# Attention scores as four products of 64 rows by 64 columns of the array, instead of two of 64 rows by 128

## The chip, the cores and the metric

The kernel runs on one core of one Trainium2 chip. The metric is device time in microseconds. Time before: 1213.56 us, the median of three runs (1212.7 to 1218.08). A core has TensorE (PE; its weight loads are listed apart, as PEld), VectorE (DVE), ScalarE (ACT), GpSimd (POOL) and SyncE (SP), which run side by side and wait for each other by semaphores.

## The reference, cut to what matters

One decoder layer on x of shape (2, 1024, 256), all in float32: causal self attention with 16 heads of 64 (rotary angles on q and k), cross attention to 77 context rows with 16 heads of 16, and a mixture of 64 experts of which each token takes 4. The change touches the two products below.

```python
q, k = (apply_rope(q), apply_rope(k))                     # (2, 16, 1024, 64)
dots = jnp.einsum('bhid,bhjd->bhij', q, k) * scale        # self attention
dots = jnp.where(causal, neg, dots)
attn = jax.nn.softmax(dots, axis=-1)
out = jnp.einsum('bhij,bhjd->bhid', attn, v)
...
scores = jnp.einsum('bhqd,bhkd->bhqk', Q, K) * scale      # cross attention, 1024 x 77
scores = jnp.where(attn_mask[:, None, :, :], -jnp.inf, scores)
```

## The kernel before, in words

The self attention goes by pairs of heads, 8 pairs in each of the 2 sequences, 16 bodies in all. The two heads of a pair lie on partitions 0 to 63 and 64 to 127 of `qk`, so a product over 64 features uses half of the rows of TensorE's array, and the two heads (`hh` = 0 and 1) use the two halves. `scores(PB, u, k)` makes the scores of query tile k (128 rows) of both heads against the keys up to the diagonal, (k + 1) x 128 columns in pieces of at most 512, each into a bank of its own; then a product in bfloat16 of `ident_b` and `causal_b` adds the mask on the diagonal (L592). There are 8 calls in a body, 128 in all. Widths of the pieces: 128, 256, 384, 512 for k = 0 to 3, and 512 + 128, 512 + 256, 512 + 384, 512 + 512 for k = 4 to 7. In the profile each float32 product appears as two weight loads and two matmul records.

After a call VectorE takes the negated maximum of each row (L1382), ScalarE the exponentials with their sums (`probs`, L1047), TensorE transposes the probabilities (`transposes`, L611), ScalarE (L1055) or VectorE (L1389) moves them to `pt`, and `values` (L626) multiplies them with v: 128 rows by 64 columns of the array, the two heads on the two halves of the columns. VectorE multiplies with the inverse sums (L1401), which reach it by DMA. Between these stand the projections of the next pair (L550, L556) and its rotation (VectorE L1374 to L1376, GpSimd L476). The order on TensorE is written out by hand: scores 2, scores 3, 4, 5, values 0, 6, 7, then 0 and 1 of the next pair, values 1, with transposes and projections between them. `scores` waits for the rotation (k = 0 and 4) and, for k = 0 and k >= 2, for the exponentials that free its bank (`s_exp`).

In the cross attention `head_scores(U)` (32 calls) multiplies `qT`, 64 partitions (4 heads) by 128 queries, with the block-diagonal `kblk` of 4 x 77 = 308 columns, for the two halves j of the partitions (L807), and adds the mask (L810). `probs_T` transposes (L821; its waits stand at L818 and L819), `head_out` (L840, and L940 for the last chunk, 256 columns at a time) makes the outputs and the sums with 77 rows by 32 columns of the array, on four strips of columns (g = 0 to 3).

`apart(eng)` (L309) is `eng.sem_inc(s_apart, 1)`: an increment of a semaphore that nobody waits for. Placed between a wait and an instruction, it takes the wait on itself. Before the change VectorE, GpSimd and SyncE use it, TensorE doesn't.

Of the kernel before, what the change touches and what calls it, by code (L numbers as in the profile page):

```python
# [27 lines left out]
P = 128  # L28
# [7 lines left out]
SK = 77  # L36
# [72 lines left out]
def build_program(nc, t):  # L109
    ctx = ExitStack()  # L110
    with ctx:
# [3 lines left out]
        def sb_in(c, name, shape, dt=F32):  # L115
            return c.enter_context(nc.sbuf_tensor(name, shape, dt))

        ps = [ctx.enter_context(nc.psum_tensor(f"bank{i}", [P, HALF], F32)) for i in range(4, 8)]
        sc = ctx.enter_context(nc.psum_tensor("scores", [P, 4, HALF], F32))
# [20 lines left out]
        qk = sb_in(m1, "qk", [P, 2, 2, SEQ])  # L140
# [74 lines left out]
        kblk = sb_in(m2, "kblk", [P, BATCH, KT, HEADS // 2, SK])  # L215
        qT = sb_in(m2, "qT", [P, 2, KT, HALF])
# [90 lines left out]
        def apart(eng):  # L307

            eng.sem_inc(s_apart, 1)  # L309
# [18 lines left out]
        def score_bank(k, hh, c):  # L328

            return 2 * hh + (k % 2 if k < 4 else c // HALF)  # L330
# [213 lines left out]
        def _(pe):  # L544
# [26 lines left out]
            def scores(PB, u, k, behind=True):  # L571

                if k in (0, 4):
                    if isinstance(PB, int) and PB == 0 and k == 0:
                        pe.wait_ge(s_rot, MOVES)
                    else:
                        pe.wait_ge(s_rot, PB * (4 * MOVES) - 2 * MOVES + MOVES * (2 if k == 0 else 4))
                    pe.wait_ge(s_first, 1 if k == 0 else 2)
                if k == 0 and behind:
                    pe.wait_ge(s_exp, PB * UNITS)  # L580
                elif k >= 2:
                    pe.wait_ge(s_exp, PB * UNITS + 2 * (k - (2 if k < 4 else 1)) + 2)
                for c in range(0, (k + 1) * P, HALF):
                    w = min(HALF, (k + 1) * P - c)
                    diag = c <= k * P < c + HALF
                    for hh in range(2):
                        rows = slice(64 * hh, 64 * (hh + 1))
                        last = pe.matmul(sc[:, score_bank(k, hh, c), 0:w], qk[rows, u, 0, k * P:(k + 1) * P], qk[rows, u, 1, c:c + w],  # L588
                                         start=True, stop=not diag)
                    if diag:  # L590
                        for hh in range(2):
                            last = pe.matmul(sc[:, score_bank(k, hh, c), w - P:w], ident_b[:], causal_b[:], start=False, stop=True)  # L592
                last.then_inc(s_s, 1)
# [105 lines left out]
            for b in range(BATCH):  # L699
                def body(PB, pair, pair2, u, use, nxt, nxt2, first):  # L700
                    seq = b + 1 if first else b
                    turn = nxt2 and isinstance(pair, int) and not first and b < BATCH - 1
                    scores(PB, u, 2)
                    transposes(PB, 0, 0)
                    transposes(PB, 0, 1)
                    scores(PB, u, 3)
                    transposes(PB, 1, 0)
                    transposes(PB, 1, 1)
                    if nxt:
                        proj(PB + 1, 1 - u, 0, seq)  # L710
                    transposes(PB, 3, 0)
                    transposes(PB, 2, 0)
                    scores(PB, u, 4)
                    transposes(PB, 2, 1)
                    if nxt:
# [78 lines left out]
            def head_scores(U):  # L794

                k, u = divmod(U, UX)
                i, m = u // 2, u % 2
                q0 = P * i
                if U >= 2:
                    pe.wait_ge(s_sub, U - 1)  # L800
                if u < 2:
                    pe.wait_ge(s_qd, KT * k + m + 1)
                    if U % (2 * UX) == 0:
                        pe.wait_ge(s_kvd, k // 2 + 1)
                for j in range(2):
                    rows = slice(64 * j, 64 * (j + 1))
                    pe.matmul(sc[:, 2 * m + j, 0:4 * SK], qT[rows, k % 2, m, q0:q0 + P],  # L807
                              kblk[rows, k // 2, m, 4 * j:4 * j + 4, :].rearrange("p h s -> p (h s)"), start=True, stop=False)
                for j in range(2):
                    last = pe.matmul(sc[:, 2 * m + j, 0:4 * SK], ident_b[:],  # L810
                                     mbias[:, k // 2, CHUNK * (k % 2) + i, :].unsqueeze(1).to_broadcast([P, 4, SK]),
                                     start=False, stop=True)
                last.then_inc(s_sx, 1)
# [90 lines left out]
            for slot in range(UNITS_X):  # L904
                back = slot - LAG
                if back >= 0:
                    probs_T(back, 0)
                head_scores(slot)
                if back >= 0:
                    probs_T(back, 1)  # L910
                if (k := chunk_at(slot, 2 * UX + 6)) is not None:
                    bases(k)
                if (k := chunk_at(slot, 2 * UX)) is not None:
                    ln2_T(k, [ob[:], pj[:]])
                if (k := chunk_at(slot, 2 * UX + 3)) is not None:
                    logits(k)
                for m in range(KT):
                    if (k := chunk_at(slot, UX + 1 + m)) is not None:
                        head_out(k, m)
                if (k := chunk_at(slot, -5)) is not None and k >= 1:  # L920
                    ln1_T(k, ps[2:4])
                if (k := chunk_at(slot, -4)) is not None and k >= 1:
                    queries(k)
                if slot == UX - 3:
                    keys_values(1, ob[:, 0:KT * SK], pj[0:SK, 0:DIM])
                if (k := chunk_at(slot, 2 * UX + 5)) is not None:
                    counts_and_ranks(k)
                if (k := chunk_at(slot, UX + 5)) is not None:
                    project(k)
# [1008 lines left out]
```

## Time and profile before

| | |
|---|---|
| median of 3 runs | 1213.56 us (1212.7 to 1218.08) |
| the profiled execution | 1214.5 us, its span 1212.7 us |
| TensorE matmul | 1032.3 us busy, 85%, 6080 records |
| TensorE weight loads | 639.7 us, 53% |
| VectorE, ScalarE, GpSimd | 704.0, 584.7, 533.7 us (58%, 48%, 44%) |
| mean granted TensorE clock | 0.924 |
| chain that ended last | PE 62%, DVE 15%, issue 7%, ACT 6% |

How to read it: the span goes from the first to the last instruction. Ends of matmuls are modelled and matmuls overlap, so the start of one group against the start of the next says more than a sum of durations. In the chain, "issue" is time in which the engine waited for nothing that the profile shows. The self attention takes from about 24 to 364 us (first sequence) and from 408 to 723 us (second), the cross attention from about 767 to 935 us.

### The profile page before, as it was taken

The numbers are of one execution on the slowest core, as the hardware profiler recorded it, in microseconds if no ns is written. First come the engines' busy times: TensorE is split into PE (matmuls) and PEld (weight loads), VectorE is DVE, ScalarE is ACT, GpSimd is POOL, SyncE is SP. The second block draws the span as 40 slices with busy tenths as digits, with TensorE's granted clock in tenths as the row PEclk, the third lists the DMA queues.
The fourth block names the chain that finished last, engine by engine and source line by source line (L and its number), as shares of the span: only waits on it lengthen the run. The fifth ranks groups of instructions, "written<-read, shape, count | busy, mean of one in ns | idle before, by whom it ended". The sixth has DMA issues, their size and how long they took to land.

```text
span 1212.7 us, 20304 instructions
## 1 busy us (share of the span) xinstructions
PE 1032.3 (85%) x6080; PEld 639.7 (53%) x6080; DVE 704.0 (58%) x1581; ACT 584.7 (48%) x1337; POOL 533.7 (44%) x470
## 2 busy tenths in 40 slices
PE   7899999997899799999999889788988619998930
PEld 4455555553554356555555545434545408887830
DVE  7755575558351656655576424665567725666638
ACT  1555655554451356555565541455555305665620
POOL 3544664455160156544664200001023775777750
PEclk9899999999899899999999989888889758999975
DMA  6021202120120221221201130070011665655527
GB/s 216 23 63 50 59 28 66 45 66 23 45 63 5 70 67 28 61 66 44 66 22 54 54 114 27 0 315 0 1 36 37 273 219 170 183 172 181 138 88 272
DMA packets 80387, 106.46 MB, mean 88 GB/s; under 512 B 12780, under 2 KB 70970, under 8 KB 79681
## 3 DMA queue, kind: packets, MB, share of 16 engines
q1 hardware_dynamic: 68800, 86.44, 22.3%
q0 software_dynamic: 9216, 17.08, 4.0%
q10 hardware_dynamic: 2304, 2.10, 0.5%
q8 instruction: 36, 0.59, 0.2%
q14 instruction: 31, 0.25, 0.1%
HBM read 84.19 MB, written 46.01 MB: 107 GB/s over the span
## 4 chain that ended last, share of the span: by engine, by line
PE 62%; DVE 15%; issue 7%; ACT 6%; DMA 4%; POOL 4%; SPq 1%; DVEq 0%; POOLq 0%; ACTq 0%
PE scores L588 12%; PE bank L626 10%; PE bank L611 8%; PE bank L556 5%; PE bank L550 4%; PE scores L760 4%; DVE nmax L1382 3%; DMA yg<-ysb,dest 3%; PE scores L1022 3%; DVE x L1854 2%; POOL xs L515 2%; PE scores L1012 2%; PE scores L592 2%; PE bank L821 2%; PE bank L840 2%
## 5 line engine op out<-in xcount | busy, mean ns | idle before, releaser
L476 POOL TENSOR_TENSOR qk<-t 32x512 f32<-32x512 f32 x248 | 314.4, 1268 | 330.9 <-DVE t L1376 288.1
L1055 ACT ACTIVATE pt<-bank 128x512 f32<-128x512 f32 (+3 forms) x320 | 148.2, 505 | 202.3 <-PE bank L611 201.9
L1382 DVE TENSOR_REDUCE nmax<-scores 128x1 f32<-128x128 f32 (+7 forms) x256 | 183.3, 753 | 99.3 <-PE scores L592 98.4
L1047 ACT ACTIVATE probs<-scores,nmax 128x128 f32<-128x128 f32 (+7 forms) x256 | 188.0, 742 | 77.6 <-DVE nmax L1382 75.3
L588 PE MATMUL scores<-qk 64*128 64x512 f32 (+3 forms) x768 | 164.2, 533 | 24.1 <-ACT probs L1047 13.6
L611 PE MATMUL bank<-ident,probs 128*128 128x128 f32 x1152 | 169.0, 279 | 16.6 <-DVE pt L1389 9.8
L611 PEld LDWEIGHTS bank<-ident,probs 128*128 128x128 f32 x1152 | 130.4, 143 | 59.6 <-issue 30.4
L537 POOL DMA_INDIRECT yg<-ysb,dest x128 | 126.1, 985 | 48.5 <-issue 27.1
L626 PE MATMUL bank<-pt,v 128*64 128x512 f32 (+3 forms) x768 | 132.8, 495 | 0.2 <-ACT pt L1055 0.2
L550 PE MATMUL bank<-xT,wbuf 128*128 128x512 f32 x256 | 120.2, 593 | 1.4 <-DVE xT L1491 1.4
L588 PEld LDWEIGHTS scores<-qk 64*128 64x128 f32 x768 | 64.9, 190 | 78.0 <-issue 47.6
L626 PEld LDWEIGHTS bank<-pt,v 128*64 128x64 f32 x768 | 52.7, 138 | 76.4 <-issue 67.9
L1022 PE MATMUL scores<-vals,hT 128*128 x256 | 80.7, 397 | 9.3 <-DVE hT L1818 8.6
L515 POOL DMA_INDIRECT xs<-x,slots x64 | 62.3, 973 | 50.0 <-DVE slots L1677 31.6
L1310 ACT ACTIVATE ksel<-keys 128x256 f32 x128 | 53.3, 417 | 55.7 <-issue 54.9
L1012 PE MATMUL scores<-xgT,ksel 128*128 128x128 f32 x512 | 79.5, 279 | 0.0
L1840 DVE COPY ysb<-scores 128x256 f32<-128x256 f32 x128 | 54.1, 423 | 38.6 <-DMA yg<-ysb,dest 21.6
L1401 DVE TENSOR_TENSOR oT<-bank,inv_b 128x512 f32 (+1 forms) x32 | 22.0, 686 | 92.2 <-PE bank L626 92.2
L1374 DVE TENSOR_TENSOR t<-bank,cos_t 128x512 f32<-128x512 f32 x64 | 44.1, 689 | 48.1 <-PE bank L550 45.7
L821 PE MATMUL bank<-ident,sx 128*77 128x128 f32 x256 | 45.6, 306 | 29.5 <-ACT ptx L1179 27.7
L1004 PE MATMUL bank<-ident,x 128*128 128x128 f32 x256 | 49.9, 278 | 22.8 <-DMA x<-xs 22.8
L1012 PEld LDWEIGHTS scores<-xgT,ksel 128*128 128x128 f32 x512 | 68.6, 195 | 0.3 <-ACT xgT L1315 0.2
(242 smaller groups left out, 1395.1 us busy)
## 6 DMA issues: line engine op xcount, KB each, us to landing
xs<-in_blank SPq DMA_DIRECT2D x16, 1056.0 KB, 6.4
x<-xs SPq DMA_DIRECT2D x128, 132.0 KB, 2.2
inv_b<-inv SPq DMA_DIRECT2D x64, 128.0 KB, 3.0
vals<-yg SPq DMA_DIRECT2D x16, 512.0 KB, 10.8
wbuf<-in_wqkv SPq DMA_DIRECT2D x16, 384.0 KB, 3.5
xb<-in_x SPq DMA_DIRECT2D x2, 1024.0 KB, 7.4
inv<-rsT SPq DMA_DIRECT2D x128, 1.0 KB
x<-xb SPq DMA_DIRECT2D x2, 1024.0 KB, 4.4
```

The source lines that it names most:

```text
L476: pool.tensor_tensor(qk[at:at + 32, u, PARTS[j] // 2, cols], t1[rows, j % 2], t2[rows, j % 2], ALU.add).then_inc(s_rot, 1)
L515: pool.indirect_dma_start(t["xs"], bass.IndirectOffsetOnAxis(ap=slots[:, c:c + 1], axis=0), x3[:, CHUNK * (k % XBUF) + i, :], None).then_i ...
L537: pool.indirect_dma_start(t["yg"], bass.IndirectOffsetOnAxis(ap=dest[:, s:s + 1], axis=0), ysb[:, s % RING, :], None, bounds_check=ASSIGNE ...
L550: last = pe.matmul(bank, wbuf[:, u, k, which * P:(which + 1) * P], xT[:, seq, k, HALF * half:HALF * (half + 1)], start=k == 0, stop=k == K ...
L588: last = pe.matmul(sc[:, score_bank(k, hh, c), 0:w], qk[rows, u, 0, k * P:(k + 1) * P], qk[rows, u, 1, c:c + w], start=True, stop=not diag)
L611: last = pe.transpose(tb[idx % 2][:, P * i:P * (i + 1)], probs[:, (2 * k + hh) % PROBS, (c + i) * P:(c + i + 1) * P], ident[:])
L626: last = pe.matmul(ob[DH * hh:DH * (hh + 1), q0:HALF], v[:, u, kt, DH * hh:DH * (hh + 1)], (pt if g else pt0)[:, hh, kt, q0:HALF], start=k ...
L1012: last = pe.matmul(sc[:, s % 2, 0:P], ksel[:, s % 4, HID * k:HID * (k + 1)], xgT[:, s % 2, P * k:P * (k + 1)], start=k == 0, stop=k == KT - 1)
L1022: pe.matmul(sc[:, 2 + s % 2, 0:DIM], hT[:, s % 2, :], vals[:, bass.ds(e, 1), :].rearrange("p o d -> p (o d)"), start=True, stop=True).then ...
L1047: act.activation(probs[:, n % PROBS, 0:(k + 1) * P], scores_of(k, hh), ACT.Exp, bias=nmax[:, n:n + 1], accum_out=rs[:, n:n + 1]).then_inc( ...
L1055: act.activation(turned(k, hh, c, n), turned_bank(idx, n), ACT.Copy).then_inc(s_ev["act"], 1)
L1382: dve.tensor_reduce(nmax[:, n:n + 1], scores_of(k, hh), axis=AX, op=ALU.max, negate=True).then_inc(s_mx, 1)
```

## The change

In `scores` and in `head_scores` each product with 128 stationary columns (queries) becomes two with 64 columns, the second written to the upper 64 partitions of the same bank. All keep their moving operand and its width. In `scores` an `apart(pe)` is put between the waits and the first product.

```diff
                 elif k >= 2:
                     pe.wait_ge(s_exp, PB * UNITS + 2 * (k - (2 if k < 4 else 1)) + 2)
+                apart(pe)
                 for c in range(0, (k + 1) * P, HALF):
                     w = min(HALF, (k + 1) * P - c)
                     diag = c <= k * P < c + HALF
                     for hh in range(2):
                         rows = slice(64 * hh, 64 * (hh + 1))
-                        last = pe.matmul(sc[:, score_bank(k, hh, c), 0:w], qk[rows, u, 0, k * P:(k + 1) * P], qk[rows, u, 1, c:c + w],
-                                         start=True, stop=not diag)
+                        for m in range(2):
+                            last = pe.matmul(sc[64 * m:64 * (m + 1), score_bank(k, hh, c), 0:w], qk[rows, u, 0, k * P + 64 * m:k * P + 64 * (m + 1)],
+                                             qk[rows, u, 1, c:c + w], start=True, stop=not diag)
...
                 for j in range(2):
                     rows = slice(64 * j, 64 * (j + 1))
-                    pe.matmul(sc[:, 2 * m + j, 0:4 * SK], qT[rows, k % 2, m, q0:q0 + P],
-                              kblk[rows, k // 2, m, 4 * j:4 * j + 4, :].rearrange("p h s -> p (h s)"), start=True, stop=False)
+                    for n in range(2):
+                        pe.matmul(sc[64 * n:64 * (n + 1), 2 * m + j, 0:4 * SK], qT[rows, k % 2, m, q0 + 64 * n:q0 + 64 * (n + 1)],
+                                  kblk[rows, k // 2, m, 4 * j:4 * j + 4, :].rearrange("p h s -> p (h s)"), start=True, stop=False)
```

## Rows read from the trace of the kernel before

**Rows 1.** Busy time by stretch, two pairs' periods: stretch, us, each engine, clock.
```profile
97.47:136.10 38.62, 38.14 (x232) 22.08 (x232) 23.05 (x39) 22.31 (x56) 21.05 (x18) 1.00 0.18 53
...
434.54:473.17 38.62, 38.14 (x232) 22.07 (x232) 23.04 (x39) 22.30 (x56) 21.04 (x18) 1.00 0.18 53
```

**Rows 2.** Chain in 97.475 to 136.099, first and last of eight L588: start, us.
```profile
97.92 1.92 PE scores L588 x8
...
131.07 1.70 PE scores L588 x8
```

**Rows 3.** Timeline of TensorE around the scores of k = 0: start, us.
```profile
105.94 0.38 PE L611 MATMUL bank<-ident,probs 128*128 128x128 f32 x2
...
106.25 0.49 PE L588 MATMUL scores<-qk 64*128 64x128 f32 x4
...
106.67 0.28 PE L592 MATMUL scores<-causal_b,ident_b 128*128 128x128 bf16 x2
```

**Rows 4.** Timeline of the weight loads of L840: start, us, idle before.
```profile
856.92 0.13 PEld L840 LDWEIGHTS bank<-ptx,vz 77*32 77x32 f32 x4 [0.30 <-issue]
857.35 0.13 PEld L840 LDWEIGHTS bank<-ptx,vz 77*32 77x32 f32 x4 [0.30 <-issue]
```

**Rows 5.** L588 in 97.8 to 99.8: duration ns, min/median/max.
```profile
L588 PEld LDWEIGHTS scores<-qk x8: 183/186/187, 97.8 to 98.8; 64*128 64x128 f32 x8
L588 PE MATMUL scores<-qk x8: 589/589/693, 97.8 to 99.2; 64*128 64x512 f32 x8
```

**Rows 6.** L626 in 108.5 to 114.3, the same columns.
```profile
L626 PEld LDWEIGHTS bank<-pt,v x32: 132/137/137, 108.6 to 114.0; 128*64 128x64 f32 x32
L626 PE MATMUL bank<-pt,v x32: 272/592/643, 108.6 to 114.2; 128*64 128x512 f32 x20, 128*64 128x384 f32 x4, 128*64 128x256 f32 x4, 128*64 128x128 f32 x4
```

**Rows 7.** L940 in 932.1 to 932.6, then its records in 932.12 to 932.15.
```profile
L940 PE MATMUL bank<-ptx,vz x11: 379/379/403, 932.1 to 932.6; 77*32 77x256 f32 x11
...
L940 PE MATMUL bank<-ptx,vz x4: 403/403/403, 932.1 to 932.1; 77*32 77x256 f32 x4
```

**Rows 8.** Chain in 767 to 935, first and last of eighteen L807.
```profile
767.21 0.72 PE scores L807 x4
...
927.36 0.72 PE scores L807 x4
```

**Rows 9.** Chain ahead of the scores of k = 5.
```profile
123.09 0.89 ACT probs L1047 x2
123.98 0.04 issue
124.03 1.12 PE scores L588 x3
```

**Rows 10.** Chain in 772 to 777, at L309 on VectorE and L821 on TensorE.
```profile
772.85 0.03 issue
772.88 0.02 DVEq L309
772.90 0.09 issue
...
776.38 0.14 issue
```

**Rows 11.** Timeline, last exponentials and first scores of k = 4 and k = 7.
```profile
119.08 0.20 ACT L1047 ACTIVATION_READ_ACCUMULATOR probs<-scores,nmax 128x1 f32 x1
...
119.85 1.35 PE L588 MATMUL scores<-qk 64*128 64x512 f32 x8
...
136.06 0.19 ACT L1047 ACTIVATION_READ_ACCUMULATOR probs<-scores,nmax 128x1 f32 x1
...
136.47 0.70 PE L588 MATMUL scores<-qk 64*128 64x512 f32 x2
```

**Rows 12.** Groups by line and shape over the whole run, L588: busy us, mean ns.
```profile
L588 PE MATMUL scores<-qk 64*128 64x512 f32 x384 | 106.9, 648 | 6.4 <-ACT probs L1047 4.8
L588 PE MATMUL scores<-qk 64*128 64x384 f32 x128 | 29.1, 533 | 8.9 <-ACT probs L1047 8.9
L588 PE MATMUL scores<-qk 64*128 64x256 f32 x128 | 21.8, 419 | 0.0
L588 PE MATMUL scores<-qk 64*128 64x128 f32 x128 | 14.4, 302 | 8.8 <-DVE xb L1597 7.7 <-DVE qk L1508 1.1
```

## The prediction

> **What bounds the kernel now.** I read first the busy time by stretch. One pair of heads in the self attention takes 38.62 us, and TensorE is busy for 38.14 us of it at the full granted clock, which is 2.4 GHz [rows 1]; no other engine is busy for more than 23.05 us of the same stretch. The stretches of two pairs, one in each sequence, are shown; they agree to 0.01 us. The reader is to see that in this stage a nanosecond off TensorE's own work is worth nearly a nanosecond, and that the change edits TensorE's work alone.
>
> Then the chain that ended last. In the period from 97.475 to 136.099 us it holds eight pieces of L588, one for each call of `scores`, the first and the last of which are shown [rows 2]. So all eight calls lie on the path, also the two whose results VectorE and ScalarE have to turn into probabilities before TensorE goes on.
>
> Then the single calls. A call is a drain of the array, a first load of weights that nothing covers, and the streaming. For k = 0 the last transposes start as a group at 105.94, the scores at 106.25 and the mask product at 106.67 [rows 3]: 0.42 us from group to group. Each fp32 product appears as two records, so four records of 128 columns are there; the two row halves (hh = 0 and 1) run side by side, and the call is 0.107 us of load, 2 x 0.107 us of streaming and about 0.10 us of drain: 0.42. The streams of both halves are therefore overlapped already, and this is the main fact of the case.
>
> **The change part by part.**
>
> *Streaming.* Each of the two products of 64 x 128 becomes two of 64 x 64. Each of the four still streams all w columns of keys. If all four run side by side, a call streams just as long as before. Nearest rows: the sums of the cross attention (L840) put four products on four column strips, and their loads come four at a time, every 0.43 us (856.92, then 857.35) [rows 4]; a record of 512 columns alone needs 0.43 us (512 / 1.2 per ns), so four strips cost one. That is four strips over the same rows; two strips on each of two row halves has no row. I take "side by side", so the streaming changes by 0.
>
> *The exposed weight load.* In a call with 128 weight columns the first matmul record lasts 693 ns against 589 for the rest, so it waits 104 ns for its weights [rows 5]. In `values` (64 weight columns, L626) it is 643 against 592, so 51 ns [rows 6]; with 32 columns 403 against 379, so 24 [rows 7]. The wait goes with the columns loaded, and two or four strips loading together don't add to it. After the change each load has 64 columns: 104 - 51 = 53 ns less for each call. The later loads lie under streaming: the narrowest record is 107 ns and a load of 128 columns takes that, so they cost nothing now and nothing after.
>
> *The start of four instead of two.* Four records of L940 start inside 0.03 us, between 932.12 and 932.15 [rows 7], so they are up to 10 ns apart; I take 7. The last of four starts 14 ns later than the last of two, and the drain counts from it. Net for a call: 53 - 14 = 39 ns.
>
> The sum for the self attention: 128 calls (16 pairs x 8), all taken as on the path, x 39 ns = 5.0 us. Cross attention (L807): of 32 calls 18 are in the chain between 767 and 935 us, first and last shown [rows 8]; 18 x 39 ns = 0.7 us. The other 14 end in a wait for DVE or ACT and give nothing there.
>
> *The added `apart(pe)`.* It puts an increment between the wait for the exponentials and the first load, so the wait now sits on an instruction of its own and not on the load. Queued behind it are the scores, and behind these the transposes and `values`, whose own waits come later. What it costs depends on whether the wait blocks. It blocks once in a pair: for k = 5, where the chain goes from `probs` over 0.04 us of issue to L588 at 124.03 [rows 9]. A wait on a separate instruction takes longer to pass on: 0.14 us from ACT to L821 at 776.38, and on VectorE the same `apart` (L309) gives 0.03 + 0.02 + 0.09 = 0.14 [rows 10]. So 0.10 us more, 16 times: 1.6 us. Some of it may be overlapped by the first load (below that, 0 is the bound); above, if the loads and matmuls of a call leave the emptied queue more slowly than now, I allow as much again, an estimate, 3.2 us. Elsewhere the wait is over before TensorE gets there. The closest is k = 7: the exponentials end at 136.25 and the scores start at 136.47, 0.22 us later against 0.14 needed; for k = 4 it is 119.28 and 119.85 [rows 11]. The cover there is the transposes that TensorE is still running. If it were gone for all 112 calls with such a wait, it would cost 11 us.
>
> *What is late next.* VectorE's maxima start when a call ends, so they come earlier by the same 39 ns, and the two places where TensorE idles in a pair (before k = 5 and before the transposes released by L1389) move with it. Nothing turns into a new wait.
>
> Sum: -5.0 - 0.7 + 1.6 = -4.1 us. The profiled execution took 1214.5 us (its span is 1212.7, 1.8 lie around it), so it would take 1210.4; it stood 0.9 us above the median of the runs, 1213.56. Against the median I forecast 1209.5 us, 0.34% less. About 0.5% (6.1 us) is what a measurement of this kernel can tell from no change.
>
> Bounds of the unknown costs. Best: no stagger, no cost of the wait, all 160 calls on the path: 160 x 53 ns = 8.5 us, 1205.1. Worst within this mechanism: the four loads go two by two, so that the load takes 107 ns as before, and only the stagger (14 ns) and the wait (0.10 us) are left: 128 x 14 ns + 1.6 + 0.3 = +3.7 us, 1217.3.
>
> *A rule that speaks against the change.* The row: on four column strips over the same rows the loads of the next round lie inside the running matmuls, 0.13 us in each 0.43 [rows 4], and for `values` the later records show no wait for weights (592 at the median) [rows 6]. The Trainium skill, "TensorE: Matmul & The Clock Gate", Part 3, What overlaps and what doesn't, says that a weight load overlaps with matmuls in flight only when their row groups differ. By that rule the two column halves of one row half could not overlap and the call would stream twice; by the rows it streams once. The sum above goes by the rows, and on the strips of L840 and L626 the trace disagrees with the rule.
>
> **The rivals.**
>
> *Slower: the two column halves of a row half go one after the other.* The place is every call, self and cross. The records of L588 stream once per two now: 192 x 0.427 + 64 x (0.320 + 0.213 + 0.107) = 123 us (counts from [rows 12], halved; columns / 1.2). That would be added again, and 32 x 2 x 0.257 = 16 us in the cross attention: about 1350 us. For it speaks that no row has both kinds of tile at once; against it that each kind overlaps by itself. It decides from 3% of the calls (4.1 of 139 us). This is also what the rule above would give.
>
> *Slower: the increment waits until the array is done.* A wait alone does not; an increment on TensorE is in no row. The scores start now 0.07 us before the record of the last transposes ends (105.94 + 0.38 = 106.32, against 106.25 [rows 3]). With an increment after that end and 0.14 us of passing on, each call starts 0.21 us later: 128 x 0.21 = 27 us, less 5.7: about 1235 us. It decides from 0.045 us a call.
>
> *Same: the load doesn't get shorter.* As worked out, 1217.3, +0.3%. For it: four loads together occur only with 32 columns. Against it: two loads of 64 columns go together, two of 128 also.
>
> *Faster by more: the best bound*, 1205 to 1207.5. For it: the drain may cover the stagger, and the wait costs little where TensorE's queue is refilled under the load.
>
> *That four tiles halve the time of a call:* 61 us less, 1152. Against it: each product keeps its w columns, and a record of 512 columns takes its 0.43 us however many run beside it [rows 4].
>
> **How the numbers follow.** Forecast (1207.5 to 1211.5): 0.60. Best bound (1205 to 1207.5): 0.16. No shorter load, or a dearer wait (1211.5 to 1217.3): 0.11. Increment behind the array: 0.06. Serial halves: 0.05. Halved calls: 0.02. The 80% range takes in the first three and goes to the bounds, 1205.0 to 1216.5, which leaves out 0.13 and the tail of the third. Faster by over 0.5% (under 1207.5): 0.16 + 0.02 + 0.02 from the edge of the forecast = 0.20. Slower by over 0.5%: 0.06 + 0.05 + 0.01 = 0.12. Within: 0.68.
>
> **What the profile after would show.** L588 with 1536 records of 64 x 64; records of 512 columns still 589 to 592 ns and the first of a call about 643; loads of about 137 ns, four starting within 0.03 us; the k = 0 call 0.38 us from group to group instead of 0.42; a pair in about 38.4 us; 128 more semaphore instructions on TensorE's queue and, before k = 5, an issue piece of 0.10 to 0.14 us where 0.04 was. Serial halves would show as L588 groups of twice the length; an increment behind the array as idle time of about 0.2 us before every L588. The prediction is wrong if the pair's period is above 38.6 or below 38.1 us.

## The result, and the profile after

In 11 runs the changed kernel takes 1208.6 us (1205.49 to 1210.41), the kernel before 1213.01 us (1211.38 to 1218.08) in the same number. The ratio is 0.9953, with a 95% interval of 0.994 to 0.9966, so between 0.34 and 0.60% faster. That is 5.7 us (4.1 to 7.3); the ratio is not the quotient of the two medians, which differ by 4.4 us. The forecast was 1209.5 us.

The profiled execution of the changed kernel is 1205.5 us against 1214.5 before. That is 9 us, twice what the medians give, so one pair of profiles must not be read for its total. From the first to the last call of `scores` it lost 3.4 us (679.4 to 676.0). The other 5.6 us come from the cross attention, which from its first to its last score product is 6.1 us shorter; the kernel before, then the changed one (stretch, us, each engine, clock, DMA share, GB/s):

```profile
767.10:930.60 163.50, 137.53 (x809) 79.51 (x808) 100.56 (x220) 90.67 (x153) 30.23 (x25) 0.86 0.18 72
...
762.50:919.90 157.40, 129.19 (x933) 72.73 (x936) 100.56 (x220) 90.54 (x153) 30.29 (x25) 0.92 0.19 75
```

The granted TensorE clock was 0.86 in the one and 0.92 in the other. In the kernels below the same stretch takes 156.9 us at a clock of 0.93 and 161.2 to 163.1 at 0.87 to 0.89, in one kernel 159.9 at 0.88. So the length of this stage goes mostly with the clock of the execution, and not with the edit. What can be read to the nanosecond is the period of a pair, which repeats, at a clock of 1.00.

TensorE's timeline of the changed kernel around k = 0, two pairs; start, length, in us. It answers to [rows 3].

```profile
106.29 0.38 PE L613 MATMUL bank<-ident,probs 128*128 128x128 f32 x2
106.60 0.45 PE L590 MATMUL scores<-qk 64*64 64x128 f32 x8
106.98 0.29 PE L594 MATMUL scores<-causal_b,ident_b 128*128 128x128 bf16 x2
...
108.08 0.66 PE L590 MATMUL scores<-qk 64*64 64x256 f32 x8
...
108.89 0.65 PE L628 MATMUL bank<-pt,v 128*64 128x512 f32 x2
```

```profile
144.99 0.45 PE L590 MATMUL scores<-qk 64*64 64x128 f32 x8
145.37 0.28 PE L594 MATMUL scores<-causal_b,ident_b 128*128 128x128 bf16 x2
```

The call is 0.38 us from group to group where it was 0.42, with eight records in place of four. From 106.60 to 144.99 is 38.39 us, the pair's period; before it was 38.62 [rows 1]. The steady periods of both sequences lie between 38.39 and 38.40 us.

The records of L590, the call k = 7, and then the first 0.04 us of the same call; durations in ns, min/median/max. They answer to [rows 5].

```profile
L590 PEld LDWEIGHTS scores<-qk x16: 129/133/133, 98.2 to 99.2; 64*64 64x64 f32 x16
L590 PE MATMUL scores<-qk x16: 589/589/641, 98.2 to 99.6; 64*64 64x512 f32 x16
...
L590 PEld LDWEIGHTS scores<-qk x4: 129/129/130, 98.2 to 98.3; 64*64 64x64 f32 x4
L590 PE MATMUL scores<-qk x4: 640/640/641, 98.2 to 98.3; 64*64 64x512 f32 x4
```

Three things can be read here: a record of 512 columns still takes 589 ns, so the streaming is untouched; the first record waits 52 ns for its weights (641 - 589) and not 104; all four tiles start within 0.04 us.

The chain ahead of k = 5 in the changed kernel (start, length, what). It answers to [rows 9].

```profile
123.25 0.89 ACT probs L1050 x2
124.13 0.14 issue
124.27 1.26 PE scores L590 x9
```

0.14 us of issue where 0.04 was: the price of the increment, at the one place of the pair where its wait blocks.

### The profile page after: what moved, and what is told of

Read it like the earlier page. It is cut to its first block, busy times and chain, and to the rows that moved or that the text cites. A ratio compares the mean times of both kernels' runs of the same rounds, so it can differ in the third digit from the quotient of the medians.

```text
span 1203.7 us, 22223 instructions
## 1 busy us (share of the span) xinstructions
PE 1019.4 (85%) x6976; PEld 617.7 (51%) x6976; DVE 703.1 (58%) x1581; ACT 585.5 (49%) x1337; POOL 534.4 (44%) x470
## 4 chain that ended last, share of the span: by engine, by line
PE 62%; DVE 15%; issue 7%; ACT 6%; DMA 5%; POOL 5%; SPq 1%; DVEq 0%; POOLq 0%; ACTq 0%
PE scores L590 12%; PE bank L628 10%; PE bank L613 8%; PE bank L556 5%; PE bank L550 4%; PE scores L762 4%; DMA yg<-ysb,dest 4%; DVE nmax L1385 3%; DVE x L1857 3%; POOL xs L515 3%; PE scores L594 2%; PE scores L1025 2%; PE bank L824 2%; PE scores L1015 2%; POOL yg L537 2%
## 5 line engine op out<-in xcount | busy, mean ns | idle before, releaser
L590 PE MATMUL scores<-qk 64*64 64x512 f32 (+3 forms) x1536 | 157.8, 511 | 25.9 <-ACT probs L1050 16.9
L590 PEld LDWEIGHTS scores<-qk 64*64 64x64 f32 x1536 | 48.5, 135 | 83.9 <-issue 83.8
```

Of the source, the lines that this page charges most:

```text
L590: last = pe.matmul(sc[64 * m:64 * (m + 1), score_bank(k, hh, c), 0:w], qk[rows, u, 0, k * P + 64 * m:k * P + 64 * (m + 1)], qk[rows, u, 1, ...
```

## The experiments

Each time stands beside that of the kernel before from the same series of runs. A difference of about 2 us or less is within the intervals, so each kernel is read by its pair's period, which I worked out from the starts of the calls k = 2, and by the views named.

**The increment alone**

```diff
                     pe.wait_ge(s_exp, PB * UNITS + 2 * (k - (2 if k < 4 else 1)) + 2)
+                apart(pe)
                 for c in range(0, (k + 1) * P, HALF):
```

> The products stay 64 rows by 128 columns; only the increment between the waits and the first product of scores is added. My theory: it costs where the wait blocks, before k = 5, 0.06 to 0.10 us a pair, and nothing elsewhere: the pair's period goes from 38.62 to 38.68 to 38.72 us, the time by +1.0 to +1.6 us, so about 1214.3 beside 1213.0. Rival: the separate instruction costs a pass of the sequencer in each of the 128 calls, 0.05 us or more: period 39.0 us, time +6 us.

The period is 38.72 us, 0.094 us more. The time is 1216.1 us against 1213.55 (ratio 1.0013, 0.9998 to 1.0027); the 1.5 us of 16 periods lie inside the interval. The chain ahead of k = 5:

```profile
123.86 0.88 ACT probs L1048 x2
124.74 0.14 issue
124.88 1.13 PE scores L589 x4
```

All other calls keep their length within 2 ns. The first load of k = 5 starts 0.065 us later behind the exponentials, and from that load to the mask product it is 0.029 us longer: the second load now follows the first at 36 ns instead of 7. It is the blocked wait alone that costs, as the prediction had it, and the rival of a price on every call falls.

**k = 5 without the increment**

```diff
-                apart(pe)
+                cols = 128 if k == 5 else 64
+                if k != 5:
+                    apart(pe)
...
-                        for m in range(2):
+                        for m in range(P // cols):
```

The products take `cols` columns in place of 64.

> The changed kernel, but the call k = 5 as before the change: two products of 64 by 128, its wait on the first load, no increment. The runs so far give both prices: the blocked wait costs 0.094 us a pair, the 64-column loads of the call give 0.04. My theory: the period falls from 38.395 to 38.34 us, the time by 0.9 us, about 1207.7. Rival, the 0.094 us is the price of all eight increments together: the period falls by 0.01 less 0.04, so it rises to 38.42.

The period is 38.345 us, 0.05 us less than in the changed kernel, as worked out. The chain has 0.04 us of issue again:

```profile
122.59 0.89 ACT probs L1052 x2
123.47 0.04 issue
123.52 1.56 PE scores L592 x8
```

The time is 1211.2 us (ratio 0.9969, 0.9952 to 0.9985), not below the changed kernel's; the 0.8 us that 16 periods give is less than what these runs can tell. The granted clock goes with the time here too: its mean over the whole execution was 0.924 in these twelve runs and 0.927 in the eleven of the changed kernel, and the five runs at 0.920 to 0.923 took 1211.0 to 1213.0 us. The period bears my theory out, the time is no proof of a gain.

**The self attention alone, and the cross attention alone**

```diff
 # self_only: in head_scores
-                    for n in range(2):
-                        pe.matmul(sc[64 * n:64 * (n + 1), 2 * m + j, 0:4 * SK], qT[rows, k % 2, m, q0 + 64 * n:q0 + 64 * (n + 1)],
+                    pe.matmul(sc[:, 2 * m + j, 0:4 * SK], qT[rows, k % 2, m, q0:q0 + P],
...
 # cross_only: the same edit of head_scores kept, scores as before and no apart(pe)
```

> The change in the self attention alone, the cross scores as two products of 64 by 128. My theory: period 38.40 us as in the changed kernel, the cross calls (L807 before) back at 0.72 us from group to group, time 0.7 us above the changed kernel, about 1209.3. Rival: the cross attention gives nothing at all, because its calls end in waits for VectorE and ScalarE: the same time as the changed kernel, 1208.6.

> The change in the cross attention alone, without the increment. My theory: the pair's period stays at 38.62 us, each cross call is 0.04 us shorter (0.68 from group to group instead of 0.72), time -0.7 us, about 1212.3. Rival: no change of the time, 1213.0, with the shorter calls given back in waits for ScalarE. The other rival, that shorter calls let ScalarE and VectorE overlap better, would give -1.5 us or more.

With the self attention alone the period is 38.40 us and the time 1207.6 us (ratio 0.9942, 0.9921 to 0.9962). With the cross attention alone the period is 38.63 us and the time 1213.1 us (ratio 0.9998, 0.9981 to 1.0014). Its calls are 0.68 us in the chain, where 0.72 was [rows 8]:

```profile
862.09 0.68 PE scores L808 x8
862.77 0.38 PE scores L811 x2
```

So what the runs can resolve of the gain is the self attention's. The cross calls are shorter by 0.04 us each, as forecast, and 18 of them are in the chain of the changed kernel as well; whether that reaches the end is open, as the interval holds everything from -2.3 to +1.7 us. A hint is the length of the stage at one and the same granted clock, 0.89: 162.3 us with the old calls (the kernel with the self attention alone), 161.2, 161.8 and 161.3 us in three profiled kernels with the new ones (k = 5 without the increment, the other order, the mask product in the same shape). It is no more than a hint: at 0.88 two kernels with the new calls take 159.9 and 162.4.

**The other order of the four products**

```diff
-                    for hh in range(2):
-                        rows = slice(64 * hh, 64 * (hh + 1))
-                        for m in range(2):
+                    for m in range(2):
+                        for hh in range(2):
+                            rows = slice(64 * hh, 64 * (hh + 1))
```

> The changed kernel with the four products of a piece in the other order: the two row halves of column half 0, then those of column half 1. My theory: the order is nothing, all four stream side by side, period 38.40 us. Rival, neighbours that share their rows hinder each other in the order of the change (or the other way round): a call changes by 0.02 us or more, the period by 0.16 or more.

Period 38.395 us, every call as long as in the changed kernel within 1 ns, 1207.9 us (ratio 0.995, 0.9936 to 0.9964). The order is nothing.

**Strips of 32 columns**

```diff
-                        for m in range(2):
-                            last = pe.matmul(sc[64 * m:64 * (m + 1), ...
+                        for m in range(4):
+                            last = pe.matmul(sc[32 * m:32 * (m + 1), ...
```

> The scores of the self attention as eight products of 64 rows by 32 columns. It parts the two terms of the sum: the first load falls by another 27 ns (51 to 24) and the last of eight starts 49 ns after the first instead of 21, so 28 ns come back. My theory: a call as long as with 64 columns, the period 38.40 us within 0.03, the time 1208.6 within 1 us. Rival, only the load counts: 8 x 27 ns less, period 38.18, time 1205.1. Rival, more than four tiles at once don't stream side by side: the narrow calls double, period above 45 us.

In the first sequence the period is 38.40 us, and the calls have the lengths of the changed kernel within 2 ns, but for 4 ns at k = 5. The records of the call k = 0, durations in ns:

```profile
L590 PE MATMUL scores<-qk x16: 269/282/294, 106.6 to 106.8; 64*32 64x128 f32 x16
```

The first ones wait 25 ns for their weights (294 - 269), and by the starts the last of the eight comes 47 ns after the first, where the last of four comes 20 ns after it. So 27 ns are won and 27 given back: each of the two terms of the net 39 ns is seen by itself. Eight tiles stream side by side. Yet the time is 1215.6 us (ratio 1.0016, 0.9998 to 1.0035), 7 us above the changed kernel. The second sequence has periods of 40.5, 40.0, 40.4 and 39.0 us. TensorE's weight loads there:

```profile
487.31 0.58 PEld L628 LDWEIGHTS bank<-pt,v 128*64 128x64 f32 x6 [0.18 <-issue]
490.18 0.21 PEld L590 LDWEIGHTS scores<-qk 64*32 64x32 f32 x16 [2.30 <-issue]
```

For 2.30 us TensorE waited for nothing that the profile shows. Between 490 and 640 us the queue that brings instructions moved 16 packets of 16 KB (queue, packets, MB, share):

```profile
q8 instruction: 16, 0.26, 0.8%
```

The changed kernel has no such line in that stretch. The two longest waits, about 2 us each, stand before k = 2 where the second and the third pass of the loop over pairs begin (a pass is two pairs). Group by group, the waits that the changed kernel lacks add up to 6.3 us, of the 7 us by which the times differ.

**Strips of 32 for k = 0 to 3 only**

```diff
+                        cols = 32 if k < 4 else 64
-                        for m in range(2):
+                        for m in range(P // cols):
```

> Eight products of 32 columns only for k = 0 to 3, four of 64 for the others: TensorE then has 312 matmul records a pair, between 280 of the changed kernel and 376 of the kernel with strips of 32 throughout, whose second sequence lost 6.3 us in waits for the fetch of TensorE's instructions. My theory, the amount of code in the loop: no fetches between about 490 and 650 us, all periods 38.40 us, time as the changed kernel, 1208.6. Rival, products of 32 columns are costly by themselves: part of the 7 us stays, in the calls k = 0 to 3. Rival, the fetch begins already with this amount: periods of 39 to 40.5 us in the second sequence.

Periods 38.39 to 38.40 us in both sequences, no packet of instructions between 490 and 640 us, 1207.2 us (ratio 0.9951, 0.993 to 0.9971). So the strips of 32 cost nothing by themselves, here or in the first sequence of the kernel before this one; the 6.3 us come and go with the packets of instructions. The reading that fits is the amount of TensorE's code in the loop, 376 matmul records a pair against 312; no amount between was tried, so where the limit lies is open. Why the same loop was not fetched anew in the first sequence of the kernel with all strips of 32 stays open; its place in the program might matter, which wasn't tried.

**The mask product in the same tile shape**

```diff
                     if diag:
                         for hh in range(2):
-                            last = pe.matmul(sc[:, score_bank(k, hh, c), w - P:w], ident_b[:], causal_b[:], start=False, stop=True)
+                            rows = slice(64 * hh, 64 * (hh + 1))
+                            for m in range(2):
+                                last = pe.matmul(sc[64 * m:64 * (m + 1), score_bank(k, hh, c), w - P:w], ident_b[rows, rows], causal_b[rows, m, :],
+                                                 start=False, stop=True)
...
-        causal_b = sb_in(ctx, "causal_b", [P, P], BF16)
+        causal_b = sb_in(ctx, "causal_b", [P, 2, P], BF16)
```

The constant holds mask rows 64 m + r at partition r of both halves.

> The changed kernel with the mask product too as four of 64 by 64 (the same mask values, stored so that each row half finds its rows), so that scores and mask use one tile shape. It tests the drain of 0.094 us at each change of shape. My theory: no drain ahead of the mask, the results reach VectorE about 0.14 us sooner (0.094 of drain, 0.05 of streaming), but the transposes behind (six of eight calls) now have the drain and a bare first load: about 0.05 us later. On the path: k = 1, 4, 6 by -0.14 each, k = 0, 2, 3, 5, 7 by +0.05 each, -0.17 us a pair: period 38.2 us, time -2.7 us, about 1206. Rival, the drain only moves and the bare load adds: period 38.7 us, time +5 us. Rival, there is no drain by shape (the 0.2 us belong to the semaphore or to the fp32 to bf16 change): scores to mask stays at 0.09 us and the period rises.

1196.6 us (1194.56 to 1197.99), ratio 0.9854 (0.9831 to 0.9876): 17 us below the kernel before and 12 below the changed one. The period is 37.71 us, 0.69 less, which 16 times over is 11 us. TensorE's timeline, k = 0 and k = 1:

```profile
142.91 0.45 PE L590 MATMUL scores<-qk 64*64 64x128 f32 x8
143.18 0.24 PE L596 MATMUL scores<-causal_b,ident_b 64*64 64x128 bf16 x4
143.35 1.09 PE L616 MATMUL bank<-ident,probs 128*128 128x128 f32 x8
```

```profile
144.37 0.66 PE L590 MATMUL scores<-qk 64*64 64x256 f32 x8
144.85 0.24 PE L596 MATMUL scores<-causal_b,ident_b 64*64 64x128 bf16 x4
145.02 0.65 PE L631 MATMUL bank<-pt,v 128*64 128x512 f32 x2
```

From scores to mask it is 0.27 us where the changed kernel has 0.38. In the changed kernel the last record of the scores starts 0.18 us after the first and streams for 0.107 (128 / 1.2 per ns), so 0.095 us are left before the mask: the drain. Here that is gone, though the step from fp32 to bfloat16 is still there; the rival that the time belonged to it falls. From mask to transposes it is 0.17 where the changed kernel has 0.12: there the drain came in, while the mask products of the two heads now stream side by side. For k = 1, where `values` with a third shape follow, one drain of two is saved: from 144.37 to 145.02 is 0.65 us, against 0.81 in the changed kernel. The mechanism is as expected, the size is not: I had -0.17 us a pair. By the starts of the groups k = 1 and k = 5 give 0.16 each (those are the two with `values` behind; I had named k = 4 and 6 beside k = 1), k = 6 and 7 give 0.15 each, and the rest loses nothing (0 to -0.02) where I had +0.05. In the rest the bare first load makes the transposes 0.05 us longer, which with the 0.04 between mask and transposes gives back most of the 0.11. For k = 6 and 7, 0.14 us of the 0.15 are gained further on, in front of transposes that wait for what the other engines make of the scores: those waits got shorter. That they did because the scores are ready sooner is argued, not tried. From the first to the last call of `scores` it is 666.1 us, 9.9 less than in the changed kernel.

## Why the prediction was right, and where it was off

*TensorE sets the pace of a pair, and all eight calls count.* Held: 0.229 us less a pair by the starts of the groups, forecast 8 x 0.039 - 0.10 = 0.21.

*Streaming unchanged.* Held, by records of 589 ns with four tiles at once, by either order, and by eight tiles with strips of 32. The rival of serial halves falls with it. By the records of k = 7, twelve of sixteen last 589 ns and show no wait for their weights, though all the while a product on the same 64 rows is streaming. So on 64 by 64 tiles too the trace disagrees with the rule of the Trainium skill, "TensorE: Matmul & The Clock Gate", Part 3, that a weight load overlaps with matmuls in flight only where the row groups differ.

*53 ns less load, 14 ns more stagger, 39 net.* Measured 52 and, from group to group, 40 to 42 ns. Counted from its first load, k = 5 gives only 11 ns, because behind the blocked wait its second load comes 36 ns after the first; the prediction had this in the price of the wait. The term of the load was read from another line with the same number of weight columns, and that was enough.

*The increment costs 0.10 us, once a pair.* Measured 0.094 alone, at k = 5 and nowhere else; without it at k = 5 the chain's piece is 0.04 us again. The rival that the increment waits for the array falls: the scores start 0.07 us before the last transposes' record ends (106.29 + 0.38 against 106.60), as before.

*Nothing turns into a new wait.* Held for the pairs: apart from the calls and the wait before k = 5, no interval between groups changes by more than 2 ns. But TensorE idles in three places of a pair and not in two: the chain before has 0.07 us of issue at 102.61, in front of the transposes of k = 7, and 0.14 us were won in that place when the mask product took the shape of the scores.

*Cross attention, 0.7 us.* The 0.04 us a call and the count of 18 are there, the 0.7 us at the end are not shown.

*The sum.* -4.1 us forecast, -4.4 measured by the medians, -5.7 (-4.1 to -7.3) by the ratio. 16 x 0.229 is 3.7 us of it, forecast 3.4; that part is shown. The rest, 0.7 us by the medians and 2.0 by the ratio, is not: the cross term may be in it, and so may the granted clock, which moves the time by more. So the mechanism and its size in the pairs were right, and that the total lands within 1 us is in part luck. "Within 0.5%" came out, near its edge.

## What to carry to other kernels

Where products already share the array by rows, splitting their columns too did not stream faster here: it shortened only the weight load that nothing covers, once after each drain, less the stagger of more tiles. Look at what stands next to such products first: here a change of tile shape costs about 0.1 us of drain, and giving a small neighbour the shape of its big one was worth almost three times the change itself. Move a wait from an instruction to a semaphore instruction only where it is long over, and watch the instruction queue when a loop's code grows.

## What the runs showed of the hardware that was not expected

- In the second sequence the loop over pairs ran without a packet of instructions between 490 and 640 us in the kernels with 280 and 312 matmul records a pair; with 376 there were 16 packets of 16 KB in its second and third pass, and TensorE stood still for up to 2.30 us at a time, 6.3 us in all.
- Eight tiles of 64 rows by 32 columns stream side by side, which was held likely without a row to show it: the call of k = 0 is as long as with four, to 1 ns.
- Behind a blocked semaphore instruction the second weight load follows the first at 36 ns instead of 7, on top of the 0.14 us in the chain where a wait on the load itself has 0.04.
